# A fused attention and FFN kernel: another order of work in the projection turns, and w2's second sign pass on ScalarE

**Profile.** How to read it: one execution, slowest core, us unless ns; L and a number is a source line. 1 busy time by engine, 2 the same in 40 slices (tenths; PEclk the granted TensorE clock), 3 DMA queues, 4 the chain that set the end, 5 groups by cost and what they waited for, 6 DMA issues and landing times.

```text
span 1094.0 us, 20836 instructions; the slowest of 8 cores (1074.0 to 1094.0 us)
## 1 busy us (share of the span) xinstructions
PE 924.6 (85%) x6324; PEld 549.9 (50%) x6324; DVE 771.6 (71%) x1347; ACT 549.2 (50%) x1126; POOL 125.1 (11%) x149
## 2 busy tenths in 40 slices
PE   2798699989987767676738958999999999999986
PEld 1443255545544324334326614848576685857532
DVE  4764358878864584444577798879798897879763
ACT  1234388767867365545555601917356280826400
POOL 3220000000000464432210000000000000000000
PEclk9899699989998979989868978999999999999989
DMA  9965989979891642333114870202002020202021
GB/s 195 256 155 147 214 229 212 252 210 261 253 257 36 216 164 78 97 97 97 58 59 152 266 264 11 79 20 78 20 30 69 21 78 1 78 2 78 1 74 42
DMA packets 56622, 134.23 MB, mean 123 GB/s; under 512 B 17730, under 2 KB 24130, under 8 KB 56516
## 3 DMA queue, kind: packets, MB, share of 16 engines
q1 hardware_dynamic: 50932, 124.42, 37.7%
q0 software_dynamic: 5584, 8.49, 5.5%
HBM read 117.26 MB, written 24.12 MB: 129 GB/s over the span
## 4 chain that ended last, share of the span: by engine, by line
PE 49%; DVE 5%; ACT 5%; issue 5%; DMA 1%; POOL 1%; DVEq 0%; ACTq 0%; POOLq 0%; SPq 0%
PE pA L948 19%; PE pM L986 18%; PE pC L965 5%; PE pM L920 4%; ACT tm L1064 2%; DVE apar L1331 2%; DMA tm<-w2t 1%; ACT Hs L1105 1%; ACT tm L1055 1%; POOL tm L1181 1%; PE pM L925 1%; ACT Ab L1092 1%; PE pA L898 1%; PE pA L910 1%; DVE amx L1235 0%
## 5 line engine op out<-in xcount | busy, mean ns | idle before, releaser
L948 PE MATMUL pA<-x3w,w1r 128*128 128x258 bf16 x2048 | 258.9, 276 | 4.8 <-POOL x3w L1161 2.2
L948 PEld LDWEIGHTS pA<-x3w,w1r 128*128 128x128 fp8e4 x2048 | 199.2, 98 | 37.8 <-issue 5.7
L465 ACT ACTIVATE Ex<-pS,negC 128x384 bf16<-128x384 f32 (+1 forms) x256 | 130.3, 573 | 38.6 <-PE pS L359 38.5
L1092 ACT CAST Ab<-pA 128x258 bf16<-128x258 f32 x256 | 95.8, 377 | 87.3 <-PE pA L948 66.4
L986 PE MATMUL pM<-B2all,wvs 128*128 128x512 fp8e4 x512 | 118.5, 390 | 9.7 <-DVE B2all L1324 9.6
L986 PE MATMUL pM<-B2all,tm 128*128 128x512 fp8e4 x512 | 114.1, 383 | 5.2 <-DVE tm L1274 5.1
L1331 DVE TENSOR_REDUCE apar<-Hs 128x256 f32<-128x2048 f32 x32 | 117.3, 3665 | 1.4 <-DVE apar L1336 1.4
L965 PE MATMUL pC<-Ab,diag 128*128 128x256 bf16 x480 | 80.8, 278 | 44.0 <-ACT Hs L1105 43.2
L1095 ACT ACTIVATE Hs<-pA,cws 128x256 f32<-128x256 f32 x96 | 46.2, 481 | 133.5 <-DVE tm L1306 133.5
L1105 ACT ACTIVATE Hs<-pC,cbs,mwc 128x256 f32<-128x256 f32 x160 | 92.7, 579 | 11.2 <-PE pC L965 4.8
L986 PEld LDWEIGHTS pM<-B2all,wvs 128*128 128x128 bf16 x512 | 50.4, 99 | 73.4 <-issue 18.2
(11 more groups left out here) (140 smaller groups left out, 1315.3 us busy)
## 6 DMA issues: line engine op xcount, KB each, us to landing
wst<-w1t SPq DMA_DIRECT2D x64, 512.0 KB, 7.2
wst<-w2t SPq DMA_DIRECT2D x32, 512.0 KB, 7.4
tm<-w2t SPq DMA_DIRECT2D x32, 512.0 KB, 5.6
xin<-x SPq DMA_DIRECT2D x16, 512.0 KB, 8.4
tm<-x SPq DMA_DIRECT2D x16, 512.0 KB, 4.8
x2sp<-tm SPq DMA_DIRECT2D x16, 512.0 KB, 2.9
tm<-x2sp SPq DMA_DIRECT2D x16, 512.0 KB, 4.9
out<-tm SPq DMA_DIRECT2D x16, 512.0 KB, 3.1
```

What stands on the lines that cost most here:

```text
L465: e.activation(out=Ex[u % 6][:, h * 384 + c0:h * 384 + c1], in_=pS[2 * (u % 2) + h][:, c0:c1], func=AF.Exp, bias=negC[:, 2 * p + h:2 * p + ...
L948: ins = e.matmul(pA[bank(n)][:, 0:258], w1r[:, d * DH + h * 128:d * DH + (h + 1) * 128], x3w[s % 2][:, d * 260 + 1:d * 260 + 259], start=( ...
L1092: ins = e.copy(Ab[n % RA][:, :], pA[bank(n)][:, 0:258])
```

**Old kernel.**

- time, median of 3: 1099.23 us (1096.02 to 1181.34)
- profiled execution: 1095.51 us; its slowest core's span 1094.0 us
- busy share of the span: PE 85%, DVE 71%, ACT 50%, POOL 11%
- 355 to 380 us (first turns): PE busy 20.73, DVE 12.10, ACT 8.45, POOL 11.47 us
- 380 to 420 us: PE 25.10, DVE 31.35, ACT 21.61, POOL 24.70 us; clock 0.83
- 420 to 552 us (turns with chunks): PE 93.55, DVE 65.55, ACT 72.53, POOL 41.32 us; clock 0.92
- 552 to 582 us (tail of the turns): PE 11.86, DVE 19.99, ACT 10.89 us; clock 0.59
- 582 to 680 us (slice 1, first product with w2): PE 79.24, DVE 82.55, ACT 30.52 us; clock 0.87; 172 GB/s
- chunk copy L1092, Silu L1105 (ACT), mean: 377 ns, 579 ns
- x3_scale L1073 (ACT, 128x1024 from int16): 1.15 us
- first projection matmuls of the 16 turns: start at 355.20, 363.26, 369.58, 375.90, 387.78, 395.50, 406.39, 424.84, 439.54, 452.93, 466.65, 482.83, 497.60, 511.05, 524.50 and 538.22 us
- last matmul group of the first product with w2: starts at 668.38, lasts 10.09 us

**Computes.**

```python
# layer 1: windowed attention, residual
x = x + layernorm(attention(layernorm(x)) @ wo + bo)
# layer 2: FFN with quantised weights and activations, residual
h = bit_linear(x, w1)            # act_quant per row (127 levels), weights in {-1,0,1}
h = depthwise_conv1d(h, conv_w, conv_b)   # 3 taps along the sequence
h = silu(h)
y = bit_linear(h, w2)
x = x + layernorm(y)
# weight_quant: clip(round(w * scale), -1, 1), scale = 1 / mean|w|
# D_MODEL 1024, D_HIDDEN 4096
```

**Modification.** The tile turns are put in another order on three engines, x3's transpose, evacuation and scaling come one turn later, the three chunks of a turn are spread between its steps, and chunks begin at turn 7 instead of 6. Apart from that, the second pass of w2's signs leaves VectorE, and ScalarE makes it by a Sign activation behind each chunk copy of slice 1.

```diff
-    FT = 6
+    FT = 7
...
# TensorE: project(t) is split into halves project(t, 0) and project(t, 1)
...
-            for t in range(NT + 3):
-                if t < NT:
-                    project(t)
+            for t in range(NT + 4):
                 if t + 1 < NT:
                     o_transpose(t + 1)
+                if t < NT:
+                    project(t, 0)
                 if t >= FT:
                     next(first, None)
-                if t >= 3:
-                    x3_transpose(t - 3)
+                if t < NT:
+                    project(t, 1)
                 if t >= FT:
                     next(first, None)
+                if t >= 4:
+                    x3_transpose(t - 4)
+                if t >= FT:
                     next(first, None)
...
# ScalarE
+            def w2_sign(k):
+                e.wait_ge(s_w2r, k + 1)
+                e.activation(out=w2r[:, k * D:(k + 1) * D], in_=t16f[k % 2], func=AF.Sign,
+                             bias=0.0, scale=1.0, saturate=False
+                             ).then_inc(s_w2t, 1)
+
             def slice_chunks(s):
                 for kind, h in act_order(s):
                     if kind == "A":
                         a_evac(s * HCH + h)
+                        if s == 1:
+                            w2_sign(h)
                     else:
                         silu(s * HCH + h)
                     yield
...
-            for t in range(NT + 3):
+            for t in range(NT + 4):
                 if t + 1 < NT:
                     o_evac(t + 1)
                 if t >= FT:
                     chunks(1)
-                if t >= 3:
-                    x3_evac(t - 3)
+                if 1 <= t <= NT:
+                    centre(t - 1)
                 if t >= FT:
                     chunks(1)
-                if 1 <= t <= NT:
-                    centre(t - 1)
+                if t >= 4:
+                    x3_evac(t - 4)
+                if 3 <= t < NT + 3:
+                    x3_scale(t - 3)
+                if t >= FT:
+                    chunks(1)
                 if t < NT:
                     project_norm(t)
-                if t >= FT:
-                    chunks(1)
-                if 2 <= t < NT + 2:
-                    x3_scale(t - 2)
...
# VectorE
-                    for k in (k0, k0 + 1):
-                        e.wait_ge(s_w2r, k + 1)
-                        e.tensor_scalar(out=w2r[:, k * D:(k + 1) * D], in0=t16f[k % 2],
-                                        scalar1=1.0, scalar2=-1.0, op0=ALU.min, op1=ALU.max,
-                                        saturate=False).then_inc(s_w2t, 1)
-                        yield
...
             for t in range(NT + 2):
+                if 1 <= t <= NT:
+                    x2_stats(t - 1)
+                if t >= 2:
+                    x3_quant(t - 2)
                 if t < NT:
                     o_stats(t)
-                if 1 <= t <= NT:
-                    x2_stats(t - 1)
-                if t < NT:
                     o_bias(t)
-                if t >= 2:
-                    x3_quant(t - 2)
...
-                        for _ in range((28, 20, 16)[g]):
+                        for _ in range((14, 10, 8)[g]):
                             next(signs, None)
```

More of the change, by code:

```diff
@@ L864, in _ @@
                     w1_load(2 * t + 3)
-                if t - 3 >= 4:
-                    x3_store(t - 3)
+                if t - 4 >= 4:
+                    x3_store(t - 4)
             for i in range(3):
@@ L892, in o_transpose @@
             def o_transpose(t):
-                if 1 <= t < 5:
+                if 1 <= t < 6:
                     e.wait_ge(s_oev, t)
-                elif t >= 5:
-                    e.wait_ge(s_x3ev, t - 4)
+                elif t >= 6:
+                    e.wait_ge(s_x3ev, t - 5)
                 for c in range(NC):
@@ L903, in x3_transpose @@
                 e.wait_ge(s_x3q, t + 1)
-                if t + 4 < NT:
-                    e.wait_ge(s_oev, t + 5)
+                if t + 5 < NT:
+                    e.wait_ge(s_oev, t + 6)
                 else:
@@ L911, in x3_transpose, with project @@
                 ins.then_inc(s_x3tr, 1)
-            def project(t):
-                e.wait_ge(s_oev, t + 1)
-                for ofs in range(2):
+            def project(t, ofs):
+                if ofs == 0:
+                    e.wait_ge(s_oev, t + 1)
                     if t >= 2:
                         e.wait_ge(s_y, t - 1)
[L918 to L927, removed]
+                po = pM[2 * (t % 2) + ofs]
+                for c in range(NC):
+                    e.matmul(po[:, :], aT[t % 2][:, c * 128:(c + 1) * 128],
+                             wvs[:, c * D + ofs * 512:c * D + (ofs + 1) * 512],
+                             start=(c == 0), stop=False)
+                if t == 0:
+                    e.wait_ge(s_brow, 1)
+                ins = e.matmul(po[:, :], ones1[:, :], borow[:, ofs * 512:(ofs + 1) * 512],
+                               start=False, stop=True)
+                if ofs == 1:
+                    ins.then_inc(s_pomm, 1)
             def a_chunk(n):
```

**Outcome.** Run time went up by 4.8%.

The changed kernel takes 1149.98 us (median of 4 runs, 1146.81 to 1150.15); the kernel before took 1097.62 us on the same chip. The ratio is 1.0484, 95% interval 1.0442 to 1.0525: slower by 52 us.

The account below looks back on a forecast made before the run. The prediction held that TensorE bounds neither changed place; the engines hand work round in a ring. It summed 1099 + 36 (turns) + 1 (tail) + 3 (slice 1) = 1139, and took 1137 us, range 1114 to 1156.

Parts of the forecast that it names:

- The row scaling waits for nearly everything the previous one started: 13.1 us.: Tile turns: residual add, statistics, quantisation, projection statistics and scaling follow one another between row scalings, 13.1 us; three early turns take 13.
- With chunks about 16 us.: Nine later tile turns: x3_evac waits for a transpose behind ScalarE's second chunk, so each takes about 16 us.
- The last row scaling comes 36 us later.: End of the 16 tile turns: the last row scaling comes near 588 instead of 551.5 us.
- The new order hides some of TensorE's waits for Silu.: Tile turns: the new order hides some TensorE waits for Silu, but closes a longer ring; no separate size given.
- Slice 1: +3 us, tail +1.: Slice 1: ScalarE's copy, Silu and sign, about 1.8 us a chunk, end it near 681, not 678 us; tail +1.
- The strongest way to the other side: turns of 12 us.: Rival: rings overlap more, chunk turns fall to 12 us, signs cost nothing, about 1090 us; within 2% had chance 0.13.

**Why the prediction was right.**

The forecast was 1137 us (1114 to 1156), slower by over 2% with a chance of 0.83; measured were 1149.98 us, a ratio of 1.0484. The direction, the mechanism and the range held; the size was 13 us short.

**The main cause of the outcome.** The new order closes a ring through the turns: the row scaling of a turn waits for the projection's statistics, these stand on VectorE behind the quantisation, the quantisation waits for the previous tile's x3_scale to free its one buffer (up to 4.5 us a turn on core 6), and x3_scale stands on ScalarE behind centre and behind a transpose that TensorE makes only after the second half of the projection and ScalarE's second chunk. With x3's evacuation and scaling ahead of centre, its transpose ahead of the projection's second half, and nothing else changed, the kernel took 1103.69 us instead of some 1146 (ratio to the kernel before 1.0113 instead of 1.0484; 1092.86 x 1.0484 is 1146), and the nine late turns, those with chunks, 122.0 instead of 154.8 us. With two buffers for the quantised tile and no change of order they took 121.4 us and the kernel a ratio of 1.0162. Two different cuts of the same wait bring the late turns back, to 5 us below the 126.8 us of the kernel before; that is shown. About 15 us of the early loss stay with either cut (73 us for six turns instead of 57.9).

**"The row scaling waits for nearly everything the previous one started: 13.1 us."** This was the price of a ring in which VectorE makes residual statistics and quantisation ahead of the projection's statistics. Right, and it is the early loss. VectorE's order put alone into the kernel before made all but the first and last of the six early turns 12.6 to 13.2 us long and cost 17.4 us there, a ratio of 1.015 over the kernel. After the change the early turns are 13.9 us apart (395.07, 408.93, 422.79), where 14 was forecast.

**"With chunks about 16 us."** This was the turn in which x3_evac waits for a transpose behind ScalarE's second chunk. Right in its steps, too small in its sum. On core 4, row scalings stand at 475.14 and 491.01 us, 15.9 us apart, and the path is the one that was forecast. On core 6 it is 17.1 us, and another leg ends last: the second half of the projection on TensorE, which takes 3.62 us for 8 matmuls, TensorE at its lower level of 1.2 GHz, where in the kernel before core 6 did the same in 1.90 us. The granted clock of these turns fell from 1.00 to 0.79 on core 6. The forecast reckoned every ring at full clock. It also left out that the first turn with chunks waits for the halo columns that GpSimd copies, the slice's edge columns for the convolution: TensorE idles 7.7 us there (2.0 in the kernel before), and that turn takes 22.5 us. Together the nine late turns cost 28.0 us more instead of the 16 that nine turns of 16 against 14.2 us give. This is the term that was mis-sized: the nine turns took 154.8 us, not 144; 6.4 of the 10.8 us are the first turn, and the rest is mostly the slower ring of four of the eight cores.

The Trainium skill, "TensorE: Matmul & The Clock Gate", section "What's actually happening", says that the throttled state is the default and that activity releases it. This case's trace agrees only in part: on core 6 the slow projection matmuls stand right behind a wait of 2.97 us, but on core 4 the same matmuls ran in 1.89 us right behind a wait of 2.96 us. So what made the clock fall on one core and not on the other is not shown.

**"The last row scaling comes 36 us later."** This does not follow from the forecast's own turns. Three of 13, three of 14 and nine of 16 us are 225 us from the first row scaling to the last, which took 184.7 us before (mean of the cores): 40 us more. Measured were 230.7 us, 46 more: the early turns were forecast at 81 us and took 75.9.

**"The new order hides some of TensorE's waits for Silu."** In the changed kernel it did not: on core 6 these waits grew from 35.6 us in the nine late turns to 44.8. Between the spread chunks TensorE has other work, but ScalarE does the Silu later too, since it stands behind centre, which waits 3.0 us for VectorE. With x3's steps ahead of centre the waits were 20.7 us, so the spread chunks do hide some of them once the ring is cut.

**"Slice 1: +3 us, tail +1."** These were the costs of the sign pass on ScalarE and of the drain behind the last turn. Low. The sign pass moved alone cost a ratio of 1.0077, about 8 us, with 5.8 us in this stage (133.6 against 127.8 us). The 20 us of work that VectorE was freed of bought nothing: ScalarE takes 1.7 to 1.8 us a chunk as reckoned, but it starts with a wait for VectorE's first pass, during which TensorE stands idle for 15.3 us, where in the kernel before it did convolutions, and its signs wait for VectorE three times more, 3.6 us together. With the sign pass put back, the rest of the change cost 2.3 us in this stage (130.1 us), where 1 was forecast.

**"The strongest way to the other side: turns of 12 us."** It did not come. A kernel with only x3's steps moved is not far from it: there the middle late turn takes 12.8 us.

VectorE's order is not the only thing that closes a ring. With it put back in the changed kernel the time was still 1138.93 us (ratio 1.0444) and the late turns took 162.5 us, since the second half of the projection, both statistics, centre, x3's steps and the third chunk's Silu then form a ring of their own, 17.1 us long. The two rings have the stretch from centre to x3_scale in common. That this stretch is long because x3's steps stand behind centre follows from the traces; x3's steps ahead of centre together with VectorE's old order were not run.

**What to carry to other kernels.**

Where several in-order engines hand tiles round, follow one tile's last step to the next tile's and add up every instruction and wait between them: that ring is the time of a turn, whatever the busy shares say. An instruction that needs nothing from this turn (here x3's evacuation and scaling, a tile three or four turns old) must not stand behind one that waits for this turn's work, and a single buffer between two engines ties their orders together; here either cut was worth about the same (121.4 and 122.0 us for the late turns). Moving a pass to the idler engine did not pay here, because that engine then stood between the bottleneck and its next work.

**What was not expected.**

- The freed 20 us of VectorE made slice 1 longer, not shorter: the pass cost about 8 us on ScalarE, although ScalarE had been idle for 68 of the 98 us of that stage (30.52 us busy).
- A Sign from int16 to fp8 of 128x1024 takes 1.06 us and needs no table load beside Silu and copies: the trace has the same two loads as before (1.28 us each), both ahead of the turns. x3_scale, of the same size with one factor per partition read from memory, takes 1.16 us. The Trainium skill, "ScalarE: Activation LUTs", section "What ACT_TABLE_LOAD costs", gives about 93 ns for each such operand; the trace agrees with 0.10 us, though the two instructions also differ in function and in output type.
- Cores that run the same program differ here with TensorE's clock: the ring took 15.9 us on core 4 (granted clock 0.88 in the late turns behind the first) and 17.1 on core 6 (0.79). In the kernel before, the late turns stayed at 13.4 us on core 6 with a clock of 1.00, while six of the eight cores had 0.91 or 0.92 and turns of up to 16.3 us. So on core 6 the longer ring cost twice: by its own waits, and by slow matmuls between them.
